# First fold, output projection, residual add and layer norm as one phase, with tile matrices grown from spread weights

## What was changed

- The fold, the output projection, the add and the layer norm are one phase, `mid_phase`; the layer norm's steps of each chunk are laid between the fold's, with one buffer for the mean and one for the variance where the phase before had two. The fold used VectorE to copy its results to `w_up`; now ScalarE copies them.
- Stages 0 to 6 of each butterfly are no longer applied item by item. For each of the eight tiles their product, a 128 x 128 matrix, is grown: TensorE spreads the weights of stages 0 to 5 over the partitions by a one-hot matrix, VectorE multiplies stage after stage, doubling the columns each time, and the weights of stage 6 come by a DMA that broadcasts them to all partitions. One matmul for each tile applies the matrix; the one of the down butterfly is turned first. 48 items (stages 7 to 9) remain.
- The weights of stages 0 to 6 and the one-hot matrix are loaded by 15 DMAs issued from ScalarE's queue at the start of the phase; the other weights and the three later chunks of the attention's output come from the sync engine's queue.
- The attention's sync queue also loads Wo at its start, and the first chunk of the attention's output once its last head pair has been stored for that chunk, both into weight tiles that are free by then.

The diff, cut to its core (lines of the code before that fall away with `butterfly_phase` and `norm_phase` are mostly left out):

```diff
+LAST_PAIR = CHUNKS - NCH
...
-def attention_phase(nc, tag, hn, ctx_t, w, wv, o_dram, ident, ones64):
+def attention_phase(nc, tag, hn, ctx_t, w, wv, o_dram, ident, ones64, ahead=None):
...
+            if ahead:
+                out_w, out_w_src, first_rows = ahead
+                sp.dma_start(out_w, out_w_src.rearrange("(k p) d -> p k d", p=P)).then_inc(ahead_in, 16)
...
+                    if ahead and g == LAST_PAIR + 1:
+                        sp.wait_ge(o_stored[LAST_PAIR % 2], 16 * (LAST_PAIR // 2 + 1))
+                        for k in range(PAIRS):
+                            sp.dma_start(first_rows[k], o_dram[k * P:(k + 1) * P, 0:CH]).then_inc(ahead_in, 16)
+            if ahead:
+                sp.wait_ge(ahead_in, 16 * (PAIRS + 1))
...
+def across_items():
     across = range(WITHIN, STAGES)
+    return [(1, st, t) for st in reversed(across) for t in range(HT0)] + [(0, st, t) for st in across for t in range(HT0)]
...
+SPREAD = WITHIN - 1
...
+def stage_columns(st):
+    return 4 * HT0 * ((1 << st) - 1), 4 * HT0 << st
...
+def mid_phase(nc, a, ident, w_up, b_up, w_down, b_out, o_dram, o_first, o_w, bo, resid, hn, ones_mean, eps):
...
+        exp_t = s.sb("exp_t", [P, HT0, WD])
+        exp_u = s.sb("exp_u", [P, HT0, WD])
+        con = [s.sb(f"con{i}", [P, HT0, D]) for i in range(2)]
+        hot = s.sb("hot", [P // 2, SPREAD, 2, P])
+        pairs = s.sb("pairs", [P // 2, 2, sum(stage_columns(SPREAD - 1))])
+        last_pairs = s.sb("last_pairs", [P, 2, HT0 * P // 2, 4])
+        grown = s.sb("grown", [P, 2, CH])
+        within = [s.sb(f"within{d}", [P, HT0, P]) for d in range(2)]
+        within_t = s.sb("within_t", [P, HT0, P])
         big = s.sb("big", [P, 2, (STAGES - WITHIN) * 4, 4])
         tmp = s.sb("tmp", [P, 4, WD])
...
+        norm = Norm(s, resid, hn, ones_mean, eps, 1, (added, lambda c: DT * (c + 1)))
...
+        def stage_bank(st):
+            n = 2 * HT0 << st
+            return (0, 2 * HT0 * ((1 << st) - 1), n) if st < SPREAD - 1 else (1, 0, n)
...
+            sp.dma_start(con[0][:, :, :], a["L0_ffn_W_con"].rearrange("(t p) d -> p t d", p=P)).then_inc(con_in, 16)
             for d, w in ((1, down_w), (0, up_w)):
                 sp.dma_start(big[:, d, :, :], w[WITHIN:].rearrange("s (k p) i j -> (s k) p (i j)", p=P).rearrange("n p e -> p n e"),
                              **slow).then_inc(big_in, 16)
+            sp.dma_start(o_bias[:, :], bo.rearrange("(k p) -> p k", p=P), **slow).then_inc(o_bias_in, 16)
             sp.dma_start(exp[:, :, :], a["L0_ffn_W_exp"].rearrange("(k p) h -> p k h", p=P)).then_inc(exp_in, 16)
+            for c in range(1, NCH):
+                sp.dma_start(o[:, :, (c - 1) * CH:c * CH], o_dram[:, c * CH:(c + 1) * CH].rearrange("(k p) q -> p k q", p=P)).then_inc(o_in[c - 1], 16)
+            sp.dma_start(exp_t[:, :, D:WD], a["L0_ffn_b_exp"].rearrange("(t p a) -> p t a", p=P, a=1), **slow).then_inc(bias_in, 16)
             sp.dma_start(upb[:, :], a["L0_ffn_up_bias"].rearrange("(t p) -> p t", p=P), **slow).then_inc(bias_in, 16)
             for i, n in enumerate(("L0_ffn_b_con", "L0_ffn_down_bias")):
                 sp.dma_start(biases[:, :, i], a[n].rearrange("(t p) -> p t", p=P), **slow).then_inc(bias_in, 16)
...
+            def out_product(c, m):
+                n = DT * c + m
+                if c and m == 0:
+                    pe.wait_ge(o_in[c - 1], 16)
+                if n >= 2:
+                    pe.wait_ge(added, n - 1)
+                for k in range(PAIRS):
+                    rows = o_first[k] if c == 0 else o[:, k, (c - 1) * CH:c * CH]
+                    last = pe.matmul(o_ps[:, n % 2, :], o_w[:, k, m * P:(m + 1) * P], rows, start=k == 0, stop=k == PAIRS - 1)
+                last.then_inc(made, 1)
+            def turn_exp():
+                pe.wait_ge(exp_in, 16)
+                for n in range(4):
+                    for j in range(4):
+                        t, k = 2 * n + j // 2, j % 2
+                        last = pe.transpose(ring[:, n, j * P:(j + 1) * P], exp[:, k, t * P:(t + 1) * P], ident[:, :])
+                    last.then_inc(ring_full, 1)
+            def spread_weights(d):
+                first = DOWN_W if d else UP_W
+                if d == 0:
+                    pe.wait_ge(hot_in, 16)
+                    pe.wait_ge(pairs_in, 16 * 2 * SPREAD)
+                for st in range(SPREAD):
+                    groups = P // 2 >> st
+                    at, size = stage_columns(st)
+                    weights = pairs[0:groups, d, at:at + size].rearrange("h (n j) -> h n j", j=2)
+                    bank, col, n = stage_bank(st)
+                    r = first + bank
+                    if st in (0, SPREAD - 1):
+                        bank_free(pe, r)
+                    for j in range(2):
+                        last = pe.matmul(ring[:, r % 4, col:col + n], hot[0:groups, st, j, :], weights[:, :, j],
+                                         start=j == 0, stop=j == 1)
+                    if st >= SPREAD - 2:
+                        last.then_inc(ring_full, 1)
+            def apply_up(half):
+                for t in range(4 * half, 4 * half + 4):
+                    r = UP + t
+                    if t == 0:
+                        pe.wait_ge(grew, WITHIN)
+                        pe.wait_ge(bias_in, 64)
+                    bank_free(pe, r)
+                    pe.matmul(ring[:, r % 4, 0:WD], within[0][:, t, :], exp_t[:, t, :], start=True, stop=True).then_inc(ring_full, 1)
+            def turn_down():
+                pe.wait_ge(grew, 2 * WITHIN)
+                for n in range(2):
+                    r = TURNED + n
+                    bank_free(pe, r)
+                    for j in range(4):
+                        last = pe.transpose(ring[:, r % 4, j * P:(j + 1) * P], within[1][:, 4 * n + j, :], ident[:, :])
+                    last.then_inc(ring_full, 1)
+            def apply_down():
+                pe.wait_ge(combined, DOWN)
+                for n in range(4):
+                    r = DOWN_OUT + n
+                    bank_free(pe, r)
+                    pe.wait_ge(act_freed, n // 2 + 1)
+                    for j in range(2):
+                        t = 2 * n + j
+                        last = pe.matmul(ring[:, r % 4, j * D:(j + 1) * D], within_t[:, t, :], con[1][:, t, :], start=True, stop=True)
+                    last.then_inc(ring_full, 1)
+            def turn_up():
+                for n in range(4):
+                    k, half = divmod(n, 2)
+                    r = UP_OUT + n
+                    bank_free(pe, r)
+                    pe.wait_ge(combined, len(items) if half else len(items) - 4)
+                    for j in range(4):
+                        t = 4 * half + j
+                        last = pe.transpose(ring[:, r % 4, j * P:(j + 1) * P], exp_u[:, t, k * P:(k + 1) * P], ident[:, :])
+                    last.then_inc(ring_full, 1)
+            out_product(0, 0)
+            out_product(0, 1)
+            turn_exp()
+            spread_weights(0)
+            norm.mean(pe, 0)
+            out_product(1, 0)
+            out_product(1, 1)
+            spread_weights(1)
+            norm.variance(pe, 0)
+            apply_up(0)
+            norm.mean(pe, 1)
+            out_product(2, 0)
+            apply_up(1)
+            out_product(2, 1)
+            turn_down()
+            norm.variance(pe, 1)
+            norm.mean(pe, 2)
+            out_product(3, 0)
+            out_product(3, 1)
+            apply_down()
+            norm.variance(pe, 2)
+            norm.mean(pe, 3)
+            turn_up()
+            norm.variance(pe, 3)
...
+            for st in range(SPREAD):
+                for d, w in enumerate((up_w, down_w)):
+                    groups = P // 2 >> st
+                    at, size = stage_columns(st)
+                    act.dma_start(pairs[0:groups, d, at:at + size].rearrange("h (t e) -> h t e", t=HT0),
+                                  w[st].rearrange("(t h l) i j -> h t (l i j)", t=HT0, h=groups)).then_inc(pairs_in, 16)
+                if st == 0:
+                    act.dma_start(hot[:, :, :, :], a["c_hot"]).then_inc(hot_in, 16)
+            for d, w in enumerate((up_w, down_w)):
+                act.dma_start(last_pairs[:, d, :, :], w[SPREAD].rearrange("k i j -> k (i j)").unsqueeze(0).broadcast_to([P, HT0 * P // 2, 4])).then_inc(last_in, 16)
+            def keep(st, d, tiles=range(HT0)):
+                for t in tiles:
+                    item = (d, st, t)
+                    m = number[item]
+                    if m >= 4:
+                        act.wait_ge(combined, m - 3)
+                    if m == 0:
+                        act.wait_ge(con_in, 16)
+                        act.wait_ge(big_in, 32)
+                    if done_before(item):
+                        act.wait_ge(combined, done_before(item))
+                    src, _ = source(item)
+                    wd = D if d else WD
+                    if src is None:
```

(184 more changed lines are left out.)

127 lines of the change are left out of this document (22 added, 105 removed).

## The program it belongs to

```python
x = x + attention(layernorm(x), ctx) @ Wo + bo      # 8 heads of 64, so Wo is 512 x 256
h = layernorm(x)                                    # the layer norm of this change
y = butterfly(h @ W_exp + b_exp, up_weights, 1024) + up_bias
y = butterfly(gelu(y), down_weights, 1024)
x = x + y @ W_con + b_con + down_bias

def butterfly(y, weights, dim):                     # 10 stages, weights (10, 512, 2, 2)
    for stage in range(10):
        s = 2 ** stage; nb = dim // (2 * s)
        a, b = y.reshape(..., nb, 2, s)[..., 0, :], y.reshape(..., nb, 2, s)[..., 1, :]
        w = weights[stage].reshape(nb, s, 2, 2)
        y = stack([w[..., 0, 0] * a + w[..., 0, 1] * b, w[..., 1, 0] * a + w[..., 1, 1] * b], -2).reshape(..., dim)
```

## Where the time went without the edit

| quantity | value |
|---|---|
| median of three executions | 2395.17 us (2392.23 to 2395.27) |
| profiled execution, its own time | 2393.95 us |
| its span in the profile | 2391.8 us |
| busy over the span: TensorE / VectorE / ScalarE / GpSimd | 89% / 58% / 43% / 57% |
| granted clock of TensorE, mean over the span | 0.958 |
| last GpSimd division of the first attention | starts at 628.76 us, takes 1.26 us |
| first matmul of the fold | 640.09 us |
| first ScalarE item of the fold | 645.78 us |
| first matmul of the layer norm | 741.77 us |
| first feed-forward instruction | 771.30 us |

### Profiler output for the unedited kernel

How to read it: one execution, slowest core, us unless ns; L and a number is a source line. 1 busy time by engine, 2 the same in 40 slices (tenths; PEclk the granted TensorE clock), 3 DMA queues, 4 the chain that set the end, 5 groups by cost and what they waited for, 6 DMA issues and landing times. The chain is left out here.

```text
span 2391.8 us, 30702 instructions
## 1 busy us (share of the span) xinstructions
PE 2122.3 (89%) x10652; PEld 1146.1 (48%) x10652; DVE 1397.1 (58%) x2694; ACT 1034.9 (43%) x1756; POOL 1360.1 (57%) x743
## 2 busy tenths in 40 slices
PE   6999999999696978999999997788989989899896
PEld 3444444444273853444444443345555555555544
DVE  5566666665287645666666671465464654646543
ACT  2344445444374313444444443154445444454441
POOL 1378888889401011789888896366344364443421
PEclk8999999999897989999999998889999999999998
DMA  2000000000300000000000002331011111210101
GB/s 89 1 5 9 6 10 10 10 6 10 121 26 1 27 1 0 1 10 10 10 5 10 10 10 74 113 98 36 18 53 33 47 45 53 54 32 21 36 1 71
DMA packets 55841, 70.60 MB, mean 30 GB/s; under 512 B 19859, under 2 KB 30744, under 8 KB 55448
## 3 DMA queue, kind: packets, MB, share of 16 engines
q1 hardware_dynamic: 52444, 67.20, 9.1%
q10 hardware_dynamic: 3260, 1.64, 0.2%
HBM read 39.32 MB, written 12.58 MB: 22 GB/s over the span
## 5 line engine op out<-in xcount | busy, mean ns | idle before, releaser
L505 POOL TENSOR_TENSOR att_psum_p<-att_probs,att_psum_p 128x1024 f32<-128x1024 f32 (+1 forms) x342 | 810.9, 2371 | 103.6 <-ACT att_probs L548 62.8
L601 DVE TENSOR_REDUCE att_mx<-att_ring 128x1 f32<-128x400 f32 (+1 forms) x1024 | 527.2, 567 | 342.2 <-PE att_ring L672 341.2
L548 ACT ACTIVATE att_probs<-att_st 128x1024 f32<-128x1024 f32 (+1 forms) x416 | 416.9, 1023 | 385.1 <-PE att_st L695 292.6
L713 PE MATMUL att_av<-att_probs,att_v 128*64 128x512 f32 (+1 forms) x1664 | 401.1, 606 | 0.0
L672 PE MATMUL att_ring<-att_k_hi,att_q_hi 64*128 64x400 f32 (+1 forms) x1024 | 270.9, 420 | 52.7 <-DVE att_q_lo L588 28.6
L1807 POOL TENSOR_TENSOR l_raw<-l_raw,l_rden 128x512 f32<-128x512 f32 x128 | 133.2, 1041 | 250.9 <-DVE l_rden L1765 250.9
L672 PEld LDWEIGHTS att_ring<-att_k_hi,att_q_hi 64*128 64x128 f32 x1024 | 139.8, 186 | 249.3 <-DVE att_mx L601 125.0
L695 PE MATMUL att_st<-att_q_hi,att_kd_hi 64*128 64x512 f32 (+1 forms) x832 | 196.9, 427 | 2.2 <-ACT att_v L540 1.4
L713 PEld LDWEIGHTS att_av<-att_probs,att_v 128*64 128x64 f32 (+1 forms) x1664 | 103.1, 137 | 178.4 <-issue 151.7
L695 PE MATMUL att_st<-att_q_lo,att_kd_hi 64*128 64x512 f32 (+1 forms) x832 | 182.0, 396 | 0.0
L1654 ACT ACTIVATE l_raw<-l_raw,l_low 128x256 f32<-128x256 f32 x256 | 127.8, 500 | 123.6 <-DVE l_low L1757 122.3
(11 more groups left out here) (228 smaller groups left out, 3577.6 us busy)
## 6 DMA issues: line engine op xcount, KB each, us to landing
l_t_sin<-l_raw SPq DMA_DIRECT2D x256, 64.0 KB, 2.0
o_scratch<-att_o_sb SPq DMA_DIRECT2D x32, 256.0 KB, 2.4
all_table<-in_c_rotary_dram SPq DMA_DIRECT2D x8, 1024.0 KB, 5.5
fold_o<-o_scratch SPq DMA_DIRECT2D x4, 1024.0 KB, 6.7
out_o<-o_scratch SPq DMA_DIRECT2D x4, 1024.0 KB, 9.7
all_wqkv<-in_L_ffn_wqkv_dram SPq DMA_DIRECT2D x2, 1536.0 KB, 9.7
l_w<-in_L_ffn_w_dram SPq DMA_DIRECT2D x2, 1364.0 KB, 6.7
load_xin<-in_x_dram SPq DMA_DIRECT2D x4, 512.0 KB, 7.1
```

The costliest lines, as they stand in the source:

```text
L505: pool.tensor_tensor(psum_p[0:rows, g % 2, :, :], probs[0:rows, n % PBUFS, :, :], a[0:rows], ALU.add).then_inc(summed, 1)
L548: act.activation(probs[0:rows, n % PBUFS, :, :], st[0:rows, n % 2, :, :], ACT.Exp, scale=DH ** -0.5).then_inc(exped, 1)
L601: dve.reduce_max(mx[:, g % 2, 4 * h + u, t:t + 1], ring[:, (r + h) % RINGS, 0:MCOLS[t][1]], AX.X).then_inc(ring_read, 1)
L713: last = pe.matmul(av[halves[h], :], v[0:rows, kt, cols], probs[0:rows, n % PBUFS, h, :], start=kt == 0, stop=kt == KT - 1)
```

## Forecast, written ahead of the run

The prediction took VectorE's fold items and the layer norm to be on the path; from 645 us, 50 us of VectorE work, 13 of stalls and 14 of tail end the phase near 723, not 770.5: 2395 - 47 = 2348 us, range 2334 to 2366.

## Measured

New time over old: 0.9904, so faster.

The changed kernel takes 2371.74 us (median of four executions, 2369.11 to 2375.63) against 2395.22 us of the kernel before: a ratio of 0.9904, 95% interval 0.9885 to 0.9924, 23 us less. The prediction was 2348 us, with a range of 2334 to 2366 us.

A forecast was written before the change was run, and what follows sets the result against it.

The forecast's parts named there:

- about 50 us of items leave: In the fold, 112 of 160 items go, taking some 50 us of VectorE's work away.
- the barrier: Between fold and layer norm: it goes too, counted inside the phase's end moving from 770.5 to near 723 us.
- the 47 us: Whole forecast saving: the phase from attention to feed-forward ends near 723 us in place of 770.5; 2395 - 47 = 2348 us.
- the 13 us allowed for stalls: From the items' start near 645 us: 13 us for three engines that wait on each other in turn.
- 50 us of VectorE work: Term of the sum from the items' start near 645 us, beside 13 us of stalls and 14 us for the end.
- 14 of tail: End of the merged phase: 14 us for the last chunk's root, reciprocal and multiply, ending near 723 us.
- VectorE's work itself: In the new phase: 48 items 21 us, growing 10, reciprocals 13.4, centrings 4.8, adds 6, copies 3, about 58 us.
- The start of the items: Stays near 645 us: the same strided weight loads come first and ScalarE issues its own loads before its first item.
- The prediction's reading of the kernel before: From 670 to 740 us VectorE is busy 63 us of 70, passing 160 items of about 0.48 us.
- TensorE's share: Projection, means, variances and new products: 60 us at full clock, perhaps 70 at a clock of 0.75 to 0.8.
- The strongest way to a slower kernel: 15 DMAs hold ScalarE and queues, late loads stall all engines; phase over 140 us, about 2402 us; slower: chance 0.04.

## Review

### Why the kernel is 23 us faster and not 47

**The main cause of the gain: 112 of 160 items are gone.** In the kernel before each item of the fold, one ScalarE multiply and one VectorE multiply-add of 0.48 us, was on the path. With the 112 items of stages 0 to 6 left out, TensorE's row swaps for them too, and nothing in their place, the stretch from the attention's end to the feed-forward fell from 142.5 to 89.0 us and the kernel to 0.9773 of its time. The change takes away the same items and puts in grown matrices; its stretch is 113.2 us. So the replacement gives back 24.2 of 53.6 us. This part of the prediction was right: about 50 us of items leave, and the items bound the fold.

**Merging the layer norm into the fold brings next to nothing.** With the norm back in a phase of its own the stretch was 116.3 us and the ratio 0.9901, against 113.2 us and 0.9904. I had counted the barrier, and the norm's overlap with the fold, as part of the 47 us. The norm's 18 us of VectorE work (four reciprocals 13.4, four centrings 4.7) moved into the fold's phase, and waits came with it: 11.7 us for the first mean and 7.6 us for the roots. In the order that was chosen the mean and the centring stand in front of the growing, which begins 37.3 us into the phase, and 29.5 us into it with the norm apart. So this is the worth of the merge as it was laid out; no run has the better order, below, without the merge.

**The step that failed was the 13 us allowed for stalls: VectorE stood idle for 29.0.** From the first item to the last multiply of the norm I counted 50 us of VectorE work, 13 of stalls and 14 of tail, 77 us. It took 95.7 us (649.52 to 745.23): 56.9 us of work, 29.0 of stalls and a tail of 9.8 (root, reciprocal and multiply of the last chunk, from 735.40). VectorE's work itself was rightly sized, 58 us forecast and 60.2 busy, but it had entered the sum as 50. The start of the items was right too: 16.6 us behind the attention's last division, 17.0 before. What was missed are two waits near the start: VectorE began its first add 5.6 us after ScalarE's first item, and behind its first items and copies it stood 11.7 us waiting for the first mean, 17.3 us together. The many short waits behind them come to the other 11.7 us, about what had been allowed for all. The long wait is a matter of queue order: W_exp landed 19.8 us after the start of the phase, and TensorE had the mean behind the turning of W_exp and the spreading of weights, while VectorE had the centring in front of the growing. With the mean put ahead of both and eight items ahead of the growing, the growing began 25.5 us into the phase and not 37.3, the stretch fell by 12.4 us and the kernel to 0.9856. The 5.6 us are not a cost by themselves: with the bias loaded first, VectorE added 11 us earlier and then waited for W_exp and the mean, and the stretch stayed at 113.1 us.

The prediction's reading of the kernel before has a slip that does not change its sum: VectorE did 147 instructions between 670 and 740 us, adds among them, and not all 160 items; the first ones ran from 646 us on.

**TensorE's share was mis-sized.** I put it at 60 us at full clock, perhaps 70. It was 81.3 us at a mean granted clock of 0.76 over the stretch. The 48 spreading matmuls took 15.2 us. Their first half took 9.01 us at the lower of the two clock levels, 1.2 GHz: TensorE had stood still for 10.1 us before the turning, and the granted clock from 662 to 674 us was 0.52. Kept busy through that wait by eleven extra matmuls, the same turning and spreading took 6.8 us and not 12.7, and the stretch fell by 6.8 us. The Trainium skill, "TensorE: Matmul & The Clock Gate", section "What's actually happening", says that the throttled state is the default and activity releases it. The trace agrees for the spreading: 9.01 us behind the idle time, 4.86 behind the extra matmuls. Idle time does not explain all of it: in the run with the extra matmuls the granted clock fell from 1.00 to 0.55 behind the spreading, without a pause in TensorE, and the first mean took 3.68 us, as long as in the changed kernel (3.73). Why it fell there is open. The total of that run (0.9894, 0.9874 to 0.9914) does not resolve the gain of its stretch.

**The fetch ahead is worth 6.7 us of the stretch.** Without it the first product came 12.0 us into the phase, the first item 22.4 us in, and the stretch was 119.9 us. The prediction had no term of its own for it. It assumed the start of the items near 645 us, as before. That came true only with this fetch: with Wo and the first chunk loaded in the phase, together with the many new loads, the first item starts 10.5 us later. The total (0.9911, 0.9887 to 0.9935) does not resolve it.

**Some of the saving was given back behind the stretch.** The stretch fell by 29.4 us, the median by 23. In the last part of the kernel, the gated layers from 780 us after the start of the feed-forward, the two traces with the fold as it was (the kernel before, and the one without stages 0 to 6) took 839.7 and 841.5 us. The six traces with the new fold took 845.5 to 850.7 us for the same 3808 matmuls. TensorE's busy time rose with it, 735 us against 740 to 745, and slices of 10 us at a granted clock of 0.83 to 0.86 stand where before it was 1.00. From 850 to 1550 us after the start of the feed-forward, slices below 0.97 number one in the kernel before, none without stages 0 to 6, and four to nine in the six. So the dips come with the longer time, and TensorE's busy time holds 4.9 of the changed kernel's 7.2 us. What brings them is not settled, and no run here isolates it. It isn't the amount of the shift alone: without stages 0 to 6 the layers start 55 us earlier and the dips are not there. The 4.2 us that the profiled attention took more are another matter: the granted clock between 120 and 160 us was 0.87 in this execution and in the one with extra matmuls, and 0.96 in the other six, before and after alike, so this looks like the draw of the execution and not like an effect of the change. The profiled execution was also the slowest of the four: by the medians 5.9 us are given back in all, not 11.4.

**The strongest way to a slower kernel**, fifteen loads that hold ScalarE and the queues until every engine waits, came in part: the queues were full (DMA share 0.92 over the first 28 us, 266 GB/s), and W_exp landed 19.8 us into the phase. Its place in the issuing queue did not decide that: issued 5.0 and not 9.2 us into the phase, it landed after 20.4 us. Which of the loads held it is not shown, since no run took any away; nor is what its late landing cost apart from the order of the queues.

### What to carry to other kernels

When a change takes work off the busiest engine, forecast the remainder from each engine's queue in order, first load to first result, and not from the sum of busy times plus an allowance: two waits in the first 41 us held 17.3 us of VectorE's idle time, more than the 13 us allowed for all of them. In a phase that starts with loads, put whatever needs no load (here a mean of rows that are already there) ahead of the instruction that waits for one; moving one such piece and eight items brought 12.4 us of the stretch (2.1 of them from a load that was there sooner), four times what merging two phases did. Expect part of a local saving to be blurred elsewhere by the granted clock: read the same unchanged stretch in both traces before the missing microseconds are looked for in the change.

### What the hardware showed that was not expected

- Work that can start 11 us earlier need not be a gain: with a 1 KB load moved to the front of its queue the first add came at 6.3 us and not 17.5 us into the phase, and the stretch was 113.1 against 113.2 us.
- 24 matmuls with moving sides of 16 to 512 columns took 9.01 us at the lower clock and 4.86 us at full clock; so small a piece of a phase was worth 4 us by where it stood.
- The granted clock fell from 1.00 to 0.55 behind those 24 small matmuls in the run with the extra matmuls, with TensorE at work without a pause from 647.2 us on.
- A VectorE multiply of 64 partitions by 1024 elements, one side read at a stride of 16 bytes and the other broadcast, took 1.99 us, while the 128 by 1024 centring took 1.18 us.
- TensorE began to turn W_exp (1 MB) 17.7 to 20.4 us after the start of the phase in the executions with the chunk fetched ahead, whether the load was issued 5.0 or 9.2 us into it. In the changed kernel up to 417 GB/s were moved meanwhile, in slices of about 1.7 us.
